# Layer 0's FFN as three f32r products, with the dequantized weights split inside the quad loop

**Profiler page.** The page is one execution under the profiler, slowest core; times in us unless marked ns, Lnnn a source line. Parts: engine busy times, 40 slices in busy tenths (PEclk is TensorE's granted clock), DMA queues, the critical chain, the costliest instruction groups (busy, mean ns, idle before and its releaser), DMA issues.

```text
span 1244.0 us, 22501 instructions
## 1 busy us (share of the span) xinstructions
PE 1060.4 (85%) x7798; PEld 735.8 (59%) x7798; DVE 562.3 (45%) x1259; ACT 252.8 (20%) x684; POOL 309.5 (25%) x261
## 2 busy tenths in 40 slices
PE   0005999899889888959999999979999789999998
PEld 0003556565556565634444444479999668677776
DVE  5984887788878887830001122252220012321211
ACT  3194222221222122210000000042221440100000
POOL 6832444343334343313332333310000000000000
PEclk9998999989999999979999999989999998999999
DMA  5123455655555655346554343172411540332221
GB/s 120 55 88 102 140 166 165 169 170 153 145 169 162 168 173 154 107 157 180 151 148 124 111 111 111 51 167 65 45 13 67 197 157 1 97 114 93 97 93 51
DMA packets 181046, 149.53 MB, mean 120 GB/s; under 512 B 117021, under 2 KB 145181, under 8 KB 180872
## 3 DMA queue, kind: packets, MB, share of 16 engines
q1 hardware_dynamic: 167672, 121.57, 35.4%
q0 software_dynamic: 7472, 26.88, 6.3%
q10 hardware_dynamic: 5856, 0.44, 0.3%
HBM read 117.27 MB, written 33.68 MB: 121 GB/s over the span
## 4 chain that ended last, share of the span: by engine, by line
PE 74%; DVE 8%; issue 6%; ACT 5%; DMA 5%; ACTq 1%; DVEq 0%; SPq 0%; POOLq 0%; POOL 0%
PE ps L1002 26%; PE ps L972 19%; PE ps L878 12%; PE ps L894 8%; DMA sorted_rows<-act,slot 4%; PE ps L1039 2%; PE ps L1095 2%; DVE ps L1274 2%; PE ps L958 1%; ACT w L662 1%; ACT w L669 1%; PE ps L887 1%; DVE w L1165 1%; DVE w L1163 1%; PE ps L1027 1%
## 5 line engine op out<-in xcount | busy, mean ns | idle before, releaser
L878 PEld LDWEIGHTS ps<-ruv,act 128*128 128x128 bf16 x3072 | 191.1, 101 | 143.3 <-ACT w L685 78.2
L878 PE MATMUL ps<-ruv,act 128*128 128x136 bf16 x3072 | 221.5, 228 | 40.8 <-ACT w L685 40.8
L1274 DVE COPY_PREDICATED ps<-w,ps 128x384 f32<-128x384 uint8 (+7 forms) x768 | 211.3, 325 | 71.9 <-PE ps L878 63.4
L972 PE MATMUL ps<-w,act 128*128 x544 | 238.3, 596 | 0.9 <-ACT act L727 0.8
L1002 PE MATMUL ps<-mt,xs 128*128 128x512 f32 x768 | 185.8, 401 | 0.0
L559 POOL TENSOR_TENSOR ruv<-w,cst 128x408 bf16<-128x408 bf16 x128 | 119.5, 957 | 243.4 <-PE ps L878 177.6
L972 PEld LDWEIGHTS ps<-w,act 128*128 128x128 f32 x544 | 102.6, 191 | 123.9 <-issue 123.9
L1002 PEld LDWEIGHTS ps<-mt,xs 128*128 128x128 f32 x768 | 145.8, 190 | 36.9 <-issue 7.4
L894 PE MATMUL ps<-ruv,w 128*32 128x512 f32 (+3 forms) x1536 | 155.4, 499 | 11.0 <-DMA ruv<-k_pad 8.6
L1002 PE MATMUL ps<-w2t,xs 128*128 128x356 f32 (+1 forms) x864 | 141.5, 326 | 3.3 <-DVE w2t L1371 3.3
L1002 PEld LDWEIGHTS ps<-w2t,xs 128*128 128x128 f32 x864 | 141.2, 189 | 3.5 <-issue 3.5
(11 more groups left out here) (200 smaller groups left out, 822.8 us busy)
## 6 DMA issues: line engine op xcount, KB each, us to landing
ruv<-k_pad SPq DMA_DIRECT2D x128, 256.0 KB, 4.0
act<-code_lo SPq DMA_DIRECT2D x128, 128.0 KB
act<-x_rows SPq DMA_DIRECT2D x32, 512.0 KB, 4.2
ruv<-sorted_rows SPq DMA_DIRECT2D x17, 520.0 KB, 3.5
w<-in_x SPq DMA_DIRECT2D x64, 128.0 KB, 5.0
out_rows<-act SPq DMA_DIRECT2D x16, 512.0 KB, 2.9
w<-in_L_ffn_W SPq DMA_DIRECT2D x8, 512.0 KB, 4.8
w<-in_L_cond_W SPq DMA_DIRECT2D x8, 512.0 KB, 5.0
```

Source lines behind the costliest of these rows:

```text
L878: mm = pe.matmul(ps[:, 2 + 2 * j + g, at:at + A17 * 8], oh[pr % 2][:, g, k * P:k * P + P], lb[pr % 2][:, g, part].rearrange("p o a -> p (o ...
L972: mm = pe.matmul(ps[:, bank, :], y_t[j % 2][:, k], w01[:, bass.ds(kind * (KC * L) + (L * k + TC * half), TC)], start=(k == 0), stop=(k == ...
L1274: ve.copy_predicated(rows[:, :, :, 0:w], m.unsqueeze(3).broadcast_to([P, 2, 8 * (end - first), w]), rows[:, :, :, w:2 * w]).then_inc(mux[s ...
```

**Starting point.**

- time, median of 3 runs: 1248.01 us (1246.0 to 1252.4)
- the profiled execution, time: 1246.09 us
- its span: 1244.0 us
- PE busy: 1060.4 us (85%)
- DVE, ACT, POOL busy: 562.3, 252.8, 309.5 us (45%, 20%, 25%)
- granted TensorE clock, mean: 0.969

**Computes.**

```python
# layer 0, after the convolution y = conv(x):
w_l = dequant_kbit(qweight, lut4, 4)      # (O, I), 16 values per row
w_h = dequant_kbit(qweight, lut8, 8)      # (O, I), 256 values per row
y_l = einsum('bsi,oi->bso', y, w_l)
y_h = einsum('bsi,oi->bso', y, w_h)
x = x + where(norm(y) > 64, y_h, y_l) + bias
# layer 1: with W1, b1, LoRA, and W2, b2, A, Bmat, LiMEs
X1 = x @ W1.T + b1 + lora(x)
x = x + X1 @ W2.T + b2 + gated_low_rank(X1)
```

**Patch.** Layer 0's weights are kept as two f32r matrices, `w_hi` (a new tile over dead space) and `w_lo` (written over `w01`); the rows are split alike, into `y_hi` (ACT) and `y_lo` (DVE). In the loop, ACT copies the 64 columns of both matrices that the quad before has made into `w_hi`, behind take 4; Pool subtracts, between its second and third `lb`, once ACT is done. Layer 1's bias sums, which lay in the DVE's part of the FFN, move to the stage of the weight product; their rows are loaded once more. `ys`, `srow`, `fill` and a few others move to other places.

```diff
+            def low_parts(q):                                  # Pool
+                pl.wait_ge(w_hi_done, q + 1)
+                pl.sem_inc(held, 1)
+                at = (slice(None), slice(None), bass.ds(q * 64, 64))
+                pl.tensor_tensor(w_lo_cols[at], w_cols[at], w_hi_cols[at].bitcast(F32), ALU.subtract
+                                 ).then_inc(w_lo_done, 1)
             def quad(q, first):                                # Pool
...
                 for pr in range(NPAIR):
                     pl.wait_ge(unit_done, q * 12 + 3 * pr + 3)
...
                     ins.then_inc(lb_done, 1)
+                    if pr == 1 and not first:
+                        low_parts(q - 1)
                     if pr == 3 and not first:
                         scatter(q - 1)
...
+            low_parts(NQ - 1)
...
+            def high_parts(q):                                 # ACT
+                ac.wait_ge(mux_free, q * 12 + 15)
+                ac.sem_inc(held, 1)
+                at = (slice(None), slice(None), bass.ds(q * 64, 64))
+                ac.activation(w_hi_cols[at], w_cols[at], ACT.Copy).then_inc(w_hi_done, 1)
-            def quad(q, last):
-                for u in range(9):
+            def quad(q, first, last):                          # ACT
+                for u in range(10):
                     take(q, u)
-                take(q, 9)
+                    if u == 4 and not first:
+                        high_parts(q - 1)
...
+            pe.wait_ge(w_lo_done, NQ)                          # PE, layer 0's FFN
             for j in range(NB):
-                pe.wait_ge(yt_done, 2 * j + 2)
+                pe.wait_ge(ylo_done, 2 * j + 2)
...
                     for k in range(KC):
-                        mm = pe.matmul(ps[:, bank, :], y_t[j % 2][:, k],
-                                       w01[:, bass.ds(kind * (KC * L) + (L * k + TC * half), TC)],
-                                       start=(k == 0), stop=(k == KC - 1))
+                        for part, (y, w) in enumerate(((y_hi, w_hi), (y_hi, w_lo), (y_lo, w_hi))):
+                            mm = pe.matmul(ps[:, bank, :], y[j % 2][:, k],
+                                           w[:, bass.ds(kind * (KC * L) + (L * k + TC * half), TC)],
+                                           start=(k == 0 and part == 0), stop=(k == KC - 1 and part == 2))
...
-            ac.wait_ge(bias_done, KC)                          # ACT, between the layers
+            ac.wait_ge(l0_full, 2 * NB)
             ac.wait_ge(aw_done, 2)
             ac.activation(w2t_hi[:, :, L:MW], aw[:, :, :], ACT.Copy).then_inc(g_hi, 1)
...
+            def y_low(j):                                      # DVE, layer 0's FFN
+                for b in range(2):
+                    ve.wait_ge(yt_done, 2 * j + b + 1)
...
+                    ve.tensor_tensor(y_lo[j % 2][at], ps[:, 4 + b].rearrange("p (k t) -> p k t", k=4),
+                                     y_hi[j % 2][at].bitcast(F32), ALU.subtract).then_inc(ylo_done, 1)
...
                 weight_lo(i + 3)                               # DVE, product of layer 1's weights
+                bias_sum(i)
```

More of the change, by code:

```diff
@@ L137, in build_kernel @@
         r3, u, v = ruv[:, 0:4 * L], ruv[:, 4 * L:6 * L], ruv[:, 6 * L:7 * L]
+        with ExitStack() as second:
+            w_hi = second.enter_context(nc.sbuf_tensor("w_hi", [P, 2 * KC * L], F32R))
+            y_split = second.enter_context(nc.sbuf_tensor("y_split", [P, 4 * L], F32R))
+            second.enter_context(nc.sbuf_tensor("ruv_kept", [P, 7 * L], F32))
+            w_lo = second.enter_context(nc.sbuf_tensor("w_lo", [P, 2 * KC * L], F32R))
         w2t = sb("w2t", [P, 2 * KC * MW], F32R)
@@ L160, in build_kernel @@
         xm = w2b[:, 2048:3072]
-        ys = act[:, :, :].rearrange("p k t -> p (k t)")[:, 0:L]
+        ys = ruv[:, 5632:5632 + L]
         code_t = w2b[:, 4096:6144].bitcast(I32).rearrange("p (k o) -> p k o", k=KC)
@@ L176, in build_kernel @@
                for i in range(2)]
-        srow = act_f[:, 0:ROW]
-        fill = act_f[:, 2560:2560 + ROW]
+        srow = ruv[:, 5632:5632 + ROW]
+        fill = r3[:, 0:ROW]
+        w_cols = w01[:, :].rearrange("p (s o) -> p s o", o=L)
+        w_hi_cols = w_hi[:, :].rearrange("p (s o) -> p s o", o=L)
+        w_lo_cols = w_lo[:, :].rearrange("p (s o) -> p s o", o=L)
         sc = w2b[:, 7888:7888 + S_END]
@@ L209, in build_kernel @@
         x1_new = [ruv[:, 2 * ROW + L * (2 + i):2 * ROW + L * (3 + i)] for i in range(2)]
-        y_t = [act_f[:, 17024 + L * i:17024 + L * i + L].rearrange("p (k t) -> p k t", k=KC) for i in range(2)]
-        bias_row = act_f[:, 17024 + 2 * L:17024 + 3 * L].rearrange("p (k l) -> p k l", k=KC)
+        y_hi = [y_split[:, L * i:L * i + L].rearrange("p (k t) -> p k t", k=KC) for i in range(2)]
+        y_lo = [y_split[:, L * i + 2 * L:L * i + 3 * L].rearrange("p (k t) -> p k t", k=KC) for i in range(2)]
+        bias_row = w2[:, 0:L].rearrange("p (k l) -> p k l", k=KC)
         lmask = act_f[:, 20096:20096 + P]
@@ L214, in build_kernel @@
         gb_t = act_f[R1_:2 * R1_, KC * T:KC * T + NT * GC].rearrange("p (t g) -> p t g", g=GC)
-        b1_row, junk2 = act_f[:, 0:L], act_f[:, L:2 * L]
-        w2_raw = [w2[:, L * n:L * n + L] for n in range(KC)]
+        w2_raw = [w2[:, L * n + L:L * n + 2 * L] for n in range(KC - 1)] + [ruv[:, 0:L]]
         w2t_hi = w2t[:, 0:KC * MW].rearrange("p (k o) -> p k o", k=KC)
@@ L221, in build_kernel @@
         raw = [w2[:, L * i:L * i + L].rearrange("p (k r) -> p k r", k=KC) for i in range(3)]
-        x_hi = [xs[:, 2 * L * i:2 * L * i + L].rearrange("p (k r) -> p k r", k=KC) for i in range(3)]
-        x_lo = [xs[:, 2 * L * i + L:2 * L * i + 2 * L].rearrange("p (k r) -> p k r", k=KC) for i in range(3)]
+        x_hi = [xs[:, 2 * L * i:2 * L * i + L].rearrange("p (k r) -> p k r", k=KC) for i in (1, 2, 0)]
+        x_lo = [xs[:, 2 * L * i + L:2 * L * i + 2 * L].rearrange("p (k r) -> p k r", k=KC) for i in (1, 2, 0)]
         mt_hi = mt[:, 0:KC * L].rearrange("p (k o) -> p k o", k=KC)
@@ L268, in build_kernel @@
         bias_row_in = sem("bias_row_in"); y_rows_in = [sem("y_rows_in0"), sem("y_rows_in1")]
-        yt_full = sem("yt_full"); yt_done = sem("yt_done"); tok_kept = sem("tok_kept")
+        yt_full = sem("yt_full"); yt_done = sem("yt_done"); ylo_done = sem("ylo_done"); w_hi_done = sem("w_hi_done"); w_lo_done = sem("w_lo_done"); b_rows_in = [sem("b_rows_in0"), sem("b_rows_in1")]; tok_kept = sem("tok_kept")
         x_rows_in = [sem("x_rows_in0"), sem("x_rows_in1")]; biased = sem("biased")
@@ L375, in _ @@
                          ).then_inc(bias_row_in, 16)
-            sp.dma_start(lmask, a["cst"][:, C_LORA:C_LORA + P]).then_inc(lmask_in, 16)
             sp.wait_ge(scattered, 16 * NB)
@@ L392, in _ @@
                     sp.wait_ge(mux[3], 12 * NQ + 1)
-                    sp.dma_start(b1_row, a["L1_cond_b"].partition_broadcast(P)).then_inc(b1_in, 16)
-                if 1 <= j <= KC:
+                if 1 <= j < KC:
                     sp.dma_start(w2_raw[j - 1], a["L1_ffn_W"][P * (j - 1):P * j, :]).then_inc(w2_in, 16)
@@ L402, in _ @@
             lora_b = a["L1_cond_lora_B"].rearrange("n (k p) r -> n p k r", p=P)
+            sp.wait_ge(yt_full, 2 * NB)
+            sp.dma_start(w2_raw[KC - 1], a["L1_ffn_W"][P * (KC - 1):P * KC, :]).then_inc(w2_in, 16)
             w1_tiles = a["L1_cond_W"].rearrange("(k p) (i c) -> i p k c", p=P, c=P)
@@ L406, in weight_tile @@
             def weight_tile(i):
-                if i < 3:
-                    sp.wait_ge(w2_full, 2 * i + 2)
-                    sp.wait_ge(bias_done, KC)
+                if i == 0:
+                    sp.wait_ge(biased, NB)
+                elif i < 3:
+                    sp.wait_ge(w2_full, 2 * i)
                 else:
@@ L446, in residual, with bias_tile @@
                 sp.dma_start(rows[t % 3], x1_tiles[t]).then_inc(rows_in[t % 3], 16)
+            def bias_tile(n):
+                if n >= 2:
+                    sp.wait_ge(junk_made, n - 1)
+                sp.dma_start(rows[n % 2], a["L1_ffn_W"][P * n:P * n + P, :]).then_inc(b_rows_in[n % 2], 16)
             for i in range(3):
                 weight_tile(i)
+            sp.dma_start(lmask, a["cst"][:, C_LORA:C_LORA + P]).then_inc(lmask_in, 16)
+            sp.dma_start(rows[2], a["L1_cond_b"].partition_broadcast(P)).then_inc(b1_in, 16)
+            for n in range(2):
+                bias_tile(n)
             sp.wait_ge(zw_made, 2)
@@ L453, in _ @@
                 lora_in(v)
-            sp.wait_ge(yt_done, 2 * NB)
-            sp.wait_ge(l0_full, 2 * NB)
-            sp.wait_ge(biased, NB)
+            for i in range(3, NW):
+                weight_tile(i)
+                if i - 1 < KC:
+                    bias_tile(i - 1)
             for i in range(2):
                 sp.wait_ge(x1_scat[i], 16 * ((NB + 1 - i) // 2))
+            sp.wait_ge(bias_done, KC + 1)
             for t in range(3):
```

(63 more changed lines are left out.)

**Forecast.** PE was taken to bound both places the change touches, the FFN and the loop. From 1248 us, less 41 (FFN) and 3 (turn), plus 70 (loop) and 2 (behind it), came 1276 us, 8 times in 10 between 1252 and 1300.

**After the run.** The edit cost 4.7% of the run time.

The changed kernel takes 1305.86 us (median, 1303.89 to 1307.77) against 1247.01 us before: the ratio is 1.0474, with a 95% interval of 1.0439 to 1.0509. It is 59 us slower; 1276 us with a range of 1252 to 1300 had been forecast, so the direction was right and the size was not.

A forecast was written before the change was run, and what follows sets the result against it.

The forecast's parts named there:

- The order of Pool's queue: Loop: Pool makes the third lb only after ACT's copy behind take 4, so unit 6 begins 6 us late each quad.
- What the stall swallows: Loop: PE's later 2.27 us wait before unit 11 shrinks by 1 to 1.5 us, leaving about 4.7 us a quad.
- The FFN's gain: Layer 0's FFN: 816 f32r matmuls at 242 ns need 197 us in place of 238.3, a gain of 41 us.
- The turn between the layers: Between the layers: moving the bias sums leaves this stretch about 3 us shorter.
- Behind the loop: After the last quad: the last split hides behind the scatters and the reload of rows, costing up to 2 us.

**Why the prediction was right about the direction and too low by 30 us.**

**The main cause.** The changed kernel is slower because in every quad Pool stands in front of the third `lb` until ACT has copied, and ACT copies only behind take 4 of the same quad; PE waits 6.46 us for that `lb`. With ACT's copy moved from take 4 to take 1, and all added work kept, the kernel took 1185.03 us in place of 1305.86. With nothing but such a wait on take 4 put into the kernel before, it went from 1247.34 to 1305.73, and PE's wait there was 3.36 us: about half of the 6.46 is the wait for take 4, the rest comes from the copy (1.06) and the subtraction (2.34) that stand behind it. That both kernels take 1306 us is chance, since the change loses 114 us in the loop and gains 48 in the FFN. With the early copy the split costs nothing that can be seen (a quad of 25.99 us after 26.66); with Pool's subtraction behind the scatter instead, the kernel took 1229.01 us.

**The order of Pool's queue: right.** The prediction read from the old timeline that the third `lb` was made 7 us ahead of need (496.42 against 503.98), and that the new order puts it behind take 4, a copy of 1.05 us, a pass of 2.15 and 1.73 of its own, 6 us late (its terms add up to 5.8). Measured are 6.46: the pass is 2.34 us, and the steps from engine to engine, some 0.5 us, come on top.

**What the stall swallows: the step that failed.** The prediction took 1 to 1.5 us off again, since "DVE, ACT and the scatter catch up" and the later wait before unit 11 should shrink from 2.27 us. It is 1.99, and short waits elsewhere took back the difference: over the 13 quads PE waited 36.0 us for ACT, after 37.3 before. All in all PE's idle time grew by 6.35 us a quad (2.88 to 9.23), as good as the whole 6.46.

DVE did no work ahead: it was idle for 7.09 us in the same stall, because its selects are fed by PE's units. The wait before unit 11 is made of DVE's own series behind unit 8 (one-hots, masking of the result, selects), which starts only after the stall. The scatter did catch up. Before, DVE waited for it between one-hots and masking, 13.7 us in 14 quads:

```profile
510.03 1.35 DVE L1308 TENSOR_SCALAR act<-act,cst 128x2048 bf16<-128x2048 uint8 x1
...
512.07 1.23 DVE L1290 TENSOR_TENSOR act<-ps,w 128x1024 f32<-128x1024 f32 x1 [0.69 <-DMA sorted_rows<-act,slot]
```

After, that wait is gone, but the one-hots in the same place take 1.85 us in place of 1.35; a pass of Pool's next `lb` is running as they begin (`lb` 513.57 to 515.30, the one-hots 514.53 to 516.38).

**What the stall does to the clock: left out.** PE's busy time for the same instructions rose by 1.24 us a quad (23.79 to 25.03) while the granted clock of the loop fell from 0.96 to 0.90. Right behind the stall it is 0.50, the lower of the two levels (1.2 and 2.4 GHz), for 3.7 us, and 18 matmuls take 2.22 us in place of 1.24:

```profile
506.40:510.10 3.70, 3.60 (x35) 2.55 (x35) 1.16 (x4) 0.00 (x0) 3.52 (x4) 0.50 0.27 46
```

The Trainium skill says in "TensorE: Matmul & The Clock Gate", Part 1 (The HAM clock gate), that the throttled state is the default and activity releases it; this window behind an idle PE agrees.

Of the loop's 15 stalls 14 are followed by 18 matmuls in 2.22 us, the last by 18 in 2.20. The kernel before had slower stretches too: in the quad of its timeline the 4.5 us behind the wait before unit 11 were granted 0.62 (514.90 to 519.40), so the 1.24 us are what came on top.

Together: 6.46 for 6 (+0.46), 0.11 swallowed for 1.3 (+1.19), and the clock, for which no term stood, 1.24. That makes 7.6 us a quad where 4.7 was forecast, and 15 x 2.9 = 43 us more than forecast for the loop.

**The FFN's gain: right, 7 us too small.** Three f32r products for one fp32 product were forecast to save 41 us, from 242 ns a matmul in the last stage. The FFN fell from 250.36 to 202.58 us, 47.8 less. In it the matmuls start 227 ns apart (three in 0.68 us, 866.10 to 866.78):

```profile
866.10 0.62 PE L1015 MATMUL ps<-w_hi,y_split 128*128 x2
866.55 0.39 PE L1015 MATMUL ps<-w_lo,y_split 128*128 x1
866.78 0.62 PE L1015 MATMUL ps<-w_hi,y_split 128*128 x2
```

Busy time over count of the last stage's row was the wrong measure: a run of 48 takes 11.46 us there, where 48 steps of 227 ns are 10.90, so the row holds the overhang at both ends of every run, and a stretch granted 0.92.

```profile
1176.56 11.46 PE L1002 MATMUL ps<-mt,xs 128*128 128x512 f32 x48
```

The difference is 816 x (242 - 227) ns = 12 us, partly offset because the old fp32 time, taken as 238.3 us by its row, is likewise some 4 us shorter from start to start (544 steps of 0.43 us).

**The turn between the layers** was forecast 3 us shorter and is 3.9 (16.52 to 12.66). **Behind the loop** the last split was given up to 2 us; the way from the last scatter of a quad to the FFN's first matmul grew from 10.8 us (545.54 to 556.37) to 11.6 (658.95 to 670.55).

The sum with measured terms: 114 for the loop and its end, -47.8, -3.9, -1.5, that is 61 us by the spans and 59 by the medians, where 28 was forecast. The loop alone was 43 us above its forecast; the FFN (7 us), the end of the loop, the turn and the last stage (some 1 us each) came out better than forecast and hid part of it.

**What to carry to other kernels.**

An in-order engine has no "one quad behind": work on old data still holds up whatever stands behind it in that engine's program, until its own last wait is over. When work is slipped into a loop, look for the first consumer of what comes next on that engine, and add up the chain from the wait's release to there; then put the wait where its release has long come, and look at what the moved work will run beside: with Pool's subtraction behind the scatter no `lb` was late, but it met DVE's one-hots, and the kernel took 44 us more than with the early copy. Do not write off part of a stall on the tensor engine against its other waits unless the engine at the end of those waits has work of its own to do in the stall, and add what the clock loses behind it.

**What the runs showed of the hardware that was not expected.**

DVE's one-hots (128 x 2048, uint8 to bf16, within SBUF) and Pool's elementwise passes hold each other up when they meet. Alone the one-hots took 1.28 us. Where Pool was in a pass as they began, they ended about 1.1 us after Pool was through, so the times read as waiting and not as running slower:

| kernel | Pool's pass, its end | one-hots, end | their length |
|---|---|---|---|
| the change (1305.86 us) | `lb`, 515.30 | 516.38 | 1.85 us |
| copy behind take 3 (1294.76 us) | subtraction, 526.20 | 527.28 | 3.36 us |
| subtraction behind the scatter (1229.01 us) | masking of rows, right behind the subtraction, 456.36 | 457.45 | 3.74 us |

A Pool pass that begins while they run is held in turn: with the copy behind take 3, Pool's four `lb` passes took 4.39 us in place of 3.41. DVE's selects out of PSUM did not stretch: beside Pool's subtraction (464.29 to 466.64) in the run with the copy behind take 1 (1185.03 us), four took 1.19 us (at 465.61), as they did in the changed kernel with Pool idle (1.19 at 497.20). The Trainium skill's "GPSIMD Engine Reference" (section 8, Key points) says that Pool shares its SBUF interfaces with DVE, with contention for DVE instructions in a 2-port mode or with two SBUF inputs; the meeting of the one-hots with Pool agrees with it, but which mode they run in no run here shows.

With the early copy a quad is 0.67 us shorter than in the kernel before, though it holds more work. 0.41 of that is PE's busy time at a granted clock of 0.98 in place of 0.96; the one-hots there have a median of 1.29 us against 1.76 before, which fits the same meeting with Pool's passes, now displaced. That link was only read from the traces and not tried.
